# A cross-attention pass with its turns in another order and another split between two engines, and a second pass with other PSUM banks

**Trace summary.** How to read it: one execution, slowest core, us unless ns; L and a number is a source line. 1 busy time by engine, 2 the same in 40 slices (tenths; PEclk the granted TensorE clock), 3 DMA queues, 4 the chain that set the end, 5 groups by cost and what they waited for, 6 DMA issues and landing times.

```text
span 1639.3 us, 37082 instructions
## 1 busy us (share of the span) xinstructions
PE 1440.9 (88%) x15312; PEld 953.9 (58%) x15312; DVE 1096.5 (67%) x1593; ACT 1049.3 (64%) x1558; POOL 90.3 (6%) x84
## 2 busy tenths in 40 slices
PE   4888888499999689999999959999998999999959
PEld 2444444377777468443333337776776777776748
DVE  4678777600000311799999988888888888888842
ACT  4778777399998023566666647777676677776711
POOL 5211111000000000400000000000000000000000
PEclk8999999799999679999999979999999999999979
DMA  3244332666764416554444486676677566697530
GB/s 127 100 140 150 131 111 94 183 173 164 176 158 131 151 49 202 179 185 177 177 177 180 181 191 130 134 134 133 132 134 133 104 134 132 132 250 135 146 116 4
DMA packets 128459, 236.48 MB, mean 144 GB/s; under 512 B 8908, under 2 KB 113830, under 8 KB 128294
## 3 DMA queue, kind: packets, MB, share of 16 engines
q1 hardware_dynamic: 128294, 234.13, 54.2%
HBM read 155.98 MB, written 78.12 MB: 143 GB/s over the span
## 4 chain that ended last, share of the span: by engine, by line
PE 53%; DVE 16%; ACT 13%; issue 13%; DMA 3%; SPq 2%; POOL 0%; DVEq 0%; POOLq 0%; ACTq 0%
PE ps L635 52%; ACT ps L1032 6%; DVE v L1211 4%; DVE v L1325 4%; DVE W L1211 3%; ACT p L1069 3%; DMA W<-keys_hi 2%; DVE p L1211 1%; ACT W L1055 1%; SPq L359 1%; DVE W L1241 1%; ACT stage L1042 1%; DVE q_all L1211 1%; ACT p L1032 1%; ACT W L1069 0%
## 5 line engine op out<-in xcount | busy, mean ns | idle before, releaser
L1032 ACT ACTIVATE p<-ps 128x512 f16<-128x512 f32 (+1 forms) x490 | 327.8, 679 | 227.0 <-PE ps L635 224.6
L1211 DVE TENSOR_TENSOR p<-ps,p 128x512 f16<-128x512 f32 (+1 forms) x467 | 351.2, 752 | 64.7 <-ACT ps L1032 50.6
L635 PEld LDWEIGHTS ps<-q_all,W 128*128 128x128 f16 (+1 forms) x3544 | 230.9, 99 | 66.2 <-issue 16.6
L635 PE MATMUL ps<-q_all,W 128*128 128x128 f16 (+2 forms) x3544 | 263.9, 227 | 5.0 <-DMA W<-keys_hi 3.7
L1032 ACT ACTIVATE ps<-ps 128x512 f32<-128x512 f32 x392 | 233.7, 596 | 0.0
L635 PE MATMUL ps<-wv,ctxT_a_hi 128*128 128x512 f16 (+1 forms) x588 | 157.6, 350 | 34.3 <-DVE v L1211 32.0
L635 PE MATMUL ps<-W,q_all 128*128 128x448 f16 (+2 forms) x684 | 145.7, 363 | 42.5 <-DVE W L1241 31.3
L635 PE MATMUL ps<-v,p 128*128 128x130 f16 x3136 | 169.3, 206 | 4.7 <-DVE p L1211 3.7
L1275 DVE TENSOR_REDUCE small<-ps 128x1 f32<-128x896 f32 x140 | 152.0, 1086 | 9.4 <-PE ps L635 6.6
L635 PE MATMUL ps<-wv,ctxT_b 128*128 128x512 f16 (+1 forms) x588 | 155.4, 346 | 0.0
L1069 ACT CAST p<-ps 128x896 f16<-128x896 f32 x180 | 150.2, 935 | 6.9 <-PE ps L635 6.4
(11 more groups left out here) (223 smaller groups left out, 1698.0 us busy)
## 6 DMA issues: line engine op xcount, KB each, us to landing
W<-keys_hi SPq DMA_DIRECT2D x56, 896.0 KB, 14.8
W<-keys_low SPq DMA_DIRECT2D x28, 896.0 KB, 12.2
keys_hi<-p SPq DMA_DIRECT2D x75, 224.0 KB, 2.0
keys_low<-p SPq DMA_DIRECT2D x75, 224.0 KB, 1.9
keys_hi<-W SPq DMA_DIRECT2D x65, 224.0 KB, 2.0
keys_low<-W SPq DMA_DIRECT2D x65, 224.0 KB, 1.9
W<-values SPq DMA_DIRECT2D x14, 960.0 KB, 9.2
W<-in_L_ffn_W_dram SPq DMA_DIRECT2D x10, 1024.0 KB, 10.0
```

Source lines behind the costliest of these rows:

```text
L635: return pe.matmul(out_, lhsT, rhs, start=start, stop=stop, **kw)
L1032: return act.activation(out_, in_, ACT.Exp, scale=scale)
L1211: return dve.tensor_tensor(out_, a, b, op)
```

**Old kernel.**

| what | value |
|---|---|
| median of 3 runs | 1640.52 us (1638.06 to 1641.6) |
| the profiled execution, its own time | 1641.54 us |
| its span in the trace | 1639.3 us |
| TensorE (PE) busy | 1440.9 us, 88% |
| VectorE (DVE) busy | 1096.5 us, 67% |
| ScalarE (ACT) busy | 1049.3 us, 64% |
| mean granted TensorE clock | 0.957 |
| chain that ended last | PE 53%, DVE 16%, ACT 13%, issue 13% |

**Reference program.**

```python
def _L0_xattn_ref(x, y, ...):          # 16 heads of 16
    q, k, v = x @ Wq + bq, y @ Wk + bk, y @ Wv + bv      # split into heads
    attn = softmax(einsum('bnhd,bmhd->bhnm', q, k) * 16 ** -0.5)
    out = einsum('bhnm,bmhd->bnhd', attn, v)
    return relu(out @ W1 + b1) @ W2 + b2

def _L1_xattn_ref(x, context, ...):    # 16 heads of 64
    q, k, v = x @ Wq, context @ Wk, context @ Wv
    attn = softmax(einsum('bihd,bjhd->bhij', q, k) * 64 ** -0.5)
    return einsum('bhij,bjhd->bihd', attn, v) @ Wo + bo

x = x + _L0_xattn_ref(layernorm(x), ctx, ...)
x = x + _L0_attn_ref(layernorm(x), ...)
x = x + _L0_ffn_ref(layernorm(x), ...)
x = x + _L1_xattn_ref(layernorm(x), ctx, ...)
x = x + _L1_attn_ref(layernorm(x), ...)
x = x + _L1_ffn_ref(layernorm(x), ...)
```

**Change tried.** In the first attention's first pass the order of turns is written out by hand: per chunk 16 score turns with the two key projections, the transposes of the next chunk and the values of the chunk before set between them. Values go in four turns of two tiles (one of one tile) instead of two of four and three. `L0.every` goes from 8 to 3: of 16 score turns per chunk 5.33 instead of 2 are reduced directly by VectorE. VectorE merges a copy one turn after the turn that made it (before: two), and takes the low part of the keys one turn after their turn (before: in the turn itself).

In the second attention's second pass scores rotate through three banks (before: four) and value products through two (before: one). The cast of the values to float16 is ScalarE's for odd tiles and VectorE's for even ones (before: all VectorE's).

```diff
--- before.py
+++ after.py
@@ -174,7 +175,7 @@
         L0.k_parts = [W[:, 12736 + 448 * n:12736 + 448 * (n + 1)].bitcast(F16) for n in range(6)]
         L0.copied = [p16_flat[:, n * CLEN:(n + 1) * CLEN] for n in range(3)]
         L0.dram = dram("keys0_hi", (256, M)), dram("keys0_low", (256, M))
-        L0.every, L0.shift_rows = 8, slice(96, 128)
+        L0.every, L0.shift_rows = 3, slice(96, 128)
         L1.n, L1.dh, L1.hp, L1.inner = 1, 64, 2, 1024
         L1.wq, L1.wk = stage[:, 0:2048], stage[:, 2048:4096]
         L1.wv, L1.wo = stage[:, 0:2048], stage[:, 2048:4096]
@@ -186,7 +187,7 @@
         L1.dram = dram("keys1_hi", (1024, M)), dram("keys1_low", (1024, M))
         L1.every, L1.shift_rows = 2, slice(64, 96)
 
-        L0.low_after, L1.low_after = 0, 2
+        L0.low_after, L1.low_after = 1, 2
         for L in (L0, L1):
             L.nI = L.inner // P
             L.nB = NCH * L.nI
@@ -214,23 +215,39 @@
 
 
 
-        def turns_of(L):
-            turns = [("ab", 0, 0), ("lo", 0, 0)] if L is L0 else []
-            turns.append(("keys", 0, 0))
-            for b in range(L.nB):
-                c, i = b // L.nI, b % L.nI
-                if L is L0 and i == 0 and c + 1 < NCH:
-                    turns += [("ab", c + 1, 0), ("lo", c + 1, 0)]
-                if b + 1 < L.nB:
+
+
+        ORDER0 = ("keys1 max values ab lo max max max max max max max keys0 max values values max values "
+                  "max max max max max max").split()
+
+        def turns_of0():
+            turns = [("ab", 0, 0), ("lo", 0, 0), ("keys", 0, 0)]
+            for c in range(NCH + 1):
+                h = u = 0
+                for kind in ORDER0:
+                    if kind == "max" and c < NCH:
+                        turns.append(("max", c, h))
+                        h += 1
+                    elif kind == "keys1" and c < NCH:
+                        turns.append(("keys", 2 * c + 1, 0))
+                    elif kind == "keys0" and c + 1 < NCH:
+                        turns.append(("keys", 2 * (c + 1), 0))
+                    elif kind in ("ab", "lo") and c + 1 < NCH:
+                        turns.append((kind, c + 1, 0))
+                    elif kind == "values" and c:
+                        turns.append(("values", c - 1, u))
+                        u += 1
+            return turns
+
+        def turns_of1():
+            turns = [("keys", 0, 0)]
+            for b in range(L1.nB):
+                if b + 1 < L1.nB:
                     turns.append(("keys", b + 1, 0))
-                turns += [("max", c, i * L.hp + j) for j in range(L.hp)]
-                if L is L0 and i == 0 and c:
-                    turns += [("values", c - 1, 0), ("values", c - 1, 1)]
-            if L is L0:
-                turns += [("values", NCH - 1, 0), ("values", NCH - 1, 1)]
+                turns += [("max", b // L1.nI, b % L1.nI * 2 + j) for j in range(2)]
             return turns
 
-        TURNS = (turns_of(L0), turns_of(L1))
+        TURNS = (turns_of0(), turns_of1())
 
         def pairs_of(L):
             pairs, before, last = [], [], {}
@@ -287,7 +304,7 @@
             if kind == "keys":
                 return [(keys_low, L.k0 + n + 1)]
             if kind == "values":
-                return [(values0_out, 2 * n + h + 1)]
+                return [(values0_out, 4 * n + h + 1)]
             if is_direct(L, n, h):
                 return [(max_reduced, N_RED[L.n, n, h])]
             return [(max_copied, N_COP[L.n, n, h])]
@@ -298,7 +315,7 @@
 
         VW0 = L0.dh + 1
         VT0, VROW = H * VW0, CH * H * VW0 + 16
-        VPARTS = ((0, 4), (4, CH))
+        VPARTS = ((0, 2), (2, 4), (4, 6), (6, CH))
         v_out = spare.bitcast(F32)
         v_in = [W[:, 11200 + n * VROW:11200 + (n + 1) * VROW] for n in range(2)]
         values_dram = dram("values0", (NCH, P, VROW), F32)
@@ -307,7 +324,14 @@
 
         KW1 = [[W[:, o:o + 3584].bitcast(F16).rearrange("p (h k) -> p h k", h=8) for o in (7168 * n, 7168 * n + 3584)]
                for n in range(2)]
-        V1_BANK, O1_BANK = 4, 5
+
+        O1_BANK = 5
+
+        def s_bank(i):
+            return ps[:, i % 3, :]
+
+        def v_bank(i):
+            return ps[:, 3 + i % 2, 0:L1.gw]
 
         def n_scored1(g, t, j):
             return 2 * NT + (g * NT + t) * 2 + j + 1
@@ -394,9 +418,8 @@
                     sp.dma_start(KW0[c % 2][32 * r:32 * (r + 1), :, :], src).then_inc(ld_keys[c % 2], 16)
 
             def store_values(c):
-                for u, (a, b) in enumerate(VPARTS):
-                    own = slice(a * VT0, b * VT0 if u == 0 else VROW)
-                    sp.wait_ge(values0_out, 2 * c + u + 1)
+                for u, own in enumerate((slice(0, 4 * VT0), slice(4 * VT0, VROW))):
+                    sp.wait_ge(values0_out, 4 * c + 2 * u + 2)
                     sp.dma_start(values_dram[c, :, own], v_out[:, own]).then_inc(st_val[u], 16)
 
             def load_values0(c):
@@ -707,7 +730,7 @@
                 a, b = VPARTS[u]
                 for t in range(a, b):
                     k = c * CH + t
-                    ins = value_products(ps[:, 2 * slot + (t - a) // 2, (t - a) % 2 * L0.gw:((t - a) % 2 + 1) * L0.gw],
+                    ins = value_products(ps[:, 2 * slot, (t - a) * L0.gw:(t - a + 1) * L0.gw],
                                          slice(k * P, (k + 1) * P), slice(0, L0.gw))
                 ins.then_inc(values0_summed, 1)
 
@@ -801,9 +824,8 @@
 
             def score1(g, t, j):
                 i, n = (g * NT + t) * 2 + j, g * NCH + t // CH
-                bank = i % 4
-                if i >= 4:
-                    pe.wait_ge(low_made, i - 3)
+                if i >= 3:
+                    pe.wait_ge(low_made, i - 2)
                 if t % CH == 0 and j == 0:
                     pe.wait_ge(ld_keys[n % 2], 48 * (NCH // 2) + 48 * (n // 2 + 1))
                     if n == 1:
@@ -813,7 +835,7 @@
                 for k in range(4):
                     hh = 4 * j + k
                     qs = slice((8 * g + hh) * P, (8 * g + hh + 1) * P)
-                    o = ps[:, bank, k * P:(k + 1) * P]
+                    o = s_bank(i)[:, k * P:(k + 1) * P]
                     mm(o, both[:, hh, own], q_one[:, qs], True, False)
                     ins = mm(o, hi[:, hh, own], q_two[:, qs], False, True)
                 ins.then_inc(scored, 1)
@@ -842,9 +864,10 @@
                 for g in range(2):
                     for t in range(NT + 1):
                         if t < NT:
-                            if g or t:
-                                pe.wait_ge(values_made, g * NT + t)
-                            value_products(ps[:, V1_BANK, 0:L1.gw], slice(t * P, (t + 1) * P),
+                            i = g * NT + t
+                            if i >= 2:
+                                pe.wait_ge(values_made, i - 1)
+                            value_products(v_bank(i), slice(t * P, (t + 1) * P),
                                            slice(g * L1.gw, (g + 1) * L1.gw)).then_inc(values_summed, 1)
                             if g == 0 and t == 0:
                                 pe.wait_ge(q_placed, 2)
@@ -1105,13 +1128,19 @@
                 for g in range(2):
                     for t in range(NT):
                         i = g * NT + t
+                        if i % 2:
+                            act.wait_ge(values_summed, i + 1)
+                            if i >= 2:
+                                act.wait_ge(weighed, NT + i - 1)
+                            act.copy(v_tile(i)[:, :, 0:L1.dh],
+                                     v_bank(i).rearrange("p (h c) -> p h c", h=8)).then_inc(values_hi_act, 1)
                         for j in range(2):
-                            bank = (2 * i + j) % 4
+                            bank = s_bank(2 * i + j)
                             act.wait_ge(scored, n_scored1(g, t, j))
                             if i >= 2:
                                 act.wait_ge(weighed, NT + i - 1)
-                            exp(p_split(0, t % 2, j), ps[:, bank, :], 1.0 / VS)
-                            exp(ps[:, bank, :], ps[:, bank, :], 1.0 / VS).then_inc(exped, 1)
+                            exp(p_split(0, t % 2, j), bank, 1.0 / VS)
+                            exp(bank, bank, 1.0 / VS).then_inc(exped, 1)
 
             def copy_attT(n, dst, bank, value):
                 nb = -(-n // 4)
@@ -1276,8 +1305,8 @@
                                           ALU.max).then_inc(max_reduced, 1)
                     if 0 <= i - L.low_after < len(turns) and turns[i - L.low_after][0] == "keys":
                         keys_low_out(L, turns[i - L.low_after][1], PAIR[L.n][i - L.low_after])
-                    if i >= 2:
-                        kind, n, h = turns[i - 2]
+                    if i >= 1 and i - 1 < len(turns):
+                        kind, n, h = turns[i - 1]
                         if kind == "max" and (L.n, n, h) in N_MRG:
                             merge(L, n, h)
```

(27 more changed lines are left out.)

**Outcome.** Change in run time: -4.3%.

The changed kernel takes 1569.91 us (median of 4 runs, 1565.42 to 1572.02), the kernel before 1641.06 us beside it. The ratio is 0.9568, 95% interval 0.9548 to 0.9588: 71 us, or 4.3%, faster. The profiled execution took 1565.42 us, the lowest of the four.

A forecast was written before the change was run, and what follows sets the result against it. Stalls between engines, none saturated, bound the first attention's first pass; TensorE, waiting on the only value bank, paced the second attention's second pass. Savings of 21 and 31 us sum to 52: 1640.5 to 1588 us, range 1568 to 1610.

The forecast's parts named there:

- The forecast was 31 us: Second attention's second pass: all 196 turns at about 2.80 us instead of 2.96 save 31 us.
- the late one waited: Second attention's second pass: of value starts 3.15 and 2.77 us apart, the late one waited for VectorE's only-bank split.
- ScalarE's casts fall into its idle time: Second attention's second pass: the value casts given to ScalarE fall into its idle time; no separate size given.
- it should cost nothing: Second attention's second pass: a third score bank instead of a fourth needs a low part slightly earlier, at no cost.
- Forecast 21 us: First attention's first pass: chunks of 17.7 instead of about 19.2 us, 1.5 us saved in each of 14: 21 us.
- VectorE's load after the move of scores from ScalarE: First attention's first pass, per chunk: ScalarE loses 3.1 us, VectorE gains 1.5 plus some 0.3; floor becomes VectorE's 16.6 us.
- a guess at the stalls left over: First attention's first pass: spreading hides most stalls, not all, so a chunk takes 17.7 us over the 16.6 us floor.
- the danger: First attention's first pass: VectorE waits for ScalarE's copies, a chunk takes 21.5 us (+32 us); slower overall 0.04.
- two touched stages: The change touches the first attention's pass over the context (21 us) and the second attention's second pass (31 us).

**Why the prediction was right, and where it was too small.**

**The outcome and its main cause.** The change saves 71 us (1641.06 to 1569.91 us). Of that, 42.5 us lie in the second attention's second pass (607.1 to 564.5 us), and the second PSUM bank for value products makes all of it. With two value banks (and three score banks) and every cast on VectorE as before, the kernel took 1573.5 us and the pass 565.4 us. With one value bank (and four score banks) and the casts shared, it took 1615.0 us and the pass 611.1 us. Another 23 us come from the order of turns in the first attention's first pass, with the low part of the keys taken a turn later, and 4.7 us from an earlier merge in the second attention's first pass. The forecast was a gain of 52 us and a time of 1588 us, with a range of 1568 to 1610, so the time lies only 2 us inside the fast end.

**Second attention's second pass: the mechanism was right, the size was not.** The forecast was 31 us (a turn from 2.96 to 2.80 us), and it came to 42.5. The step that failed was the reading of two successive turns of 3.15 and 2.77 us, of which only "the late one waited" for the split of the value bank (the cast and the subtraction by which VectorE empties it). In the stretch read of the trace before, all four starts of value products stand 0.06 us behind the end of a split, the early ones too. The early ones waited as well: they come 0.78 to 0.80 us after the start of the weighing ahead of them, where 0.69 to 0.70 us is enough in the changed kernel. They show no idle time only because the weighing is drawn to a modelled end. What repeats is a circle of 5.93 us for two turns: values, scores, four exponentials on ScalarE, the low part of the last of them on VectorE, and behind that the split, for which the values of the turn after next wait. TensorE's own work in a turn is therefore not 2.77 us: with the wait gone, turns take 2.70 to 2.72 us in the mean. The pace that counts in a circle is its length divided by its turns; the idle time in the rows was 0.31 us for two turns, the loss by this reckoning 5.93 - 2 x 2.70 = 0.53 us. The Trainium skill (Perfetto Trace Analysis, Identifying the Most-Contended Engine) says that the busy share of matmuls is no good measure of the room that is left, because they are pipelined. From 1100 to 1200 us TensorE was busy for 94.56 of 100 us before, which left 5.4% to win; the regular turn became 8% shorter (2.97 to 2.72 us), so the trace agrees.

**The shared cast.** The forecast had ScalarE's casts fall into its idle time, which they do, but they bring nothing: with two value banks VectorE alone did all casts at 93.87 of 100 us busy and a mean turn of 2.70 us. Without the bank they brought nothing either, because only odd tiles were split sooner and two turns still took 5.97 us.

**Three score banks instead of four cost nothing that matters.** Between 1000 and 1440 us the changed kernel's TensorE waited once for a low part ahead of scores: 2.1 us at 1212 us, where the first group of eight heads ends. A second wait for a low part, 1.9 us, stands ahead of the last weighing of that group, and the kernel before had it too (1.85 us). So the forecast ("it should cost nothing") holds but for some 2 us.

**First attention's first pass: the size was right, the reason half right.** Forecast 21 us, measured 23. A chunk was said to go from 19.2 to 17.7 us; (305.0 - 281.7) / 14 makes it 1.7 us shorter, with VectorE 95% busy after. The forecast named the right cause of the stalls, the long value and key turns that stand together. But it worked its number from VectorE's load after the move of scores from ScalarE (16.6 us in a chunk) and a guess at the stalls left over, and that move gave no time, so that the size came out is in part luck. With the old split of scores and the new order the kernel took 1572.7 us and the pass ended at 284.3 us, like the changed one; with the new split and the old order it took 1588.4 us and the pass ended at 299.9 us, 5 us sooner than before and no more than equal passes differ from trace to trace. So the split raised VectorE's load (from 90 to 95% in the new order) and gave no time. What cost time was a chain around the key turns: TensorE's long turns stood together, ScalarE waited for the key products (42.5 us in 190), VectorE for ScalarE's high part of the keys (29.9 us), TensorE for VectorE's low part (23.1 us). In the changed kernel the same waits are 17.9, 6.3 and 2.4 us in 170, with the new order alone 6.3, 8.8 and 0.7 us, but with the new split in the old order 45.5, 17.4 and 21.5 us. With the low part back in its own turn the pass ended at 290.1 us, so that edit carries a part of the 23 us, some 5 to 10. The merge one turn earlier was not taken back in this pass. What the prediction named as the danger, VectorE waiting for ScalarE's copies, came to 0.9 us in 170. The Trainium skill (Perfetto Trace Analysis, Optimization Strategy) says that a kernel whose most loaded engine changes over time may gain from interleaving those regimes; the run with the order alone agrees, with 20.6 us (304.97 to 284.34 us).

**What was not forecast at all.** The prediction spoke of two touched stages. The merge sits in a function that both first passes call, and with it one turn earlier the second attention's first pass fell from 299.5 to 294.8 us; with two turns put back there alone it took 299.5 us again. In that run TensorE waited 3.1 us in 200 for the low part of the keys, behind which the merge stands in the changed kernel and ahead of which it stood before.

**Left open.** About 5 us of the difference between the two traces lie in the small blocks and the first attention's second pass, which the change does not touch. The seven traces with the changed kernel's code there differ by up to 3.7 us, so no cause is claimed for it.

**What to carry to other kernels.**

Follow a wait back until it meets itself. Here the instruction that frees a bank stood in VectorE's queue behind work that waits for ScalarE, which waits for TensorE, which waits for the bank. The circle's length divided by its turns was the pace, and a second buffer at the point that closes it was worth 42 us, where relieving VectorE was worth nothing. Before crediting a move of work between two engines, ask whether either was the limit; here neither of the two moves was worth time, while an order of turns was worth most of 23 us. And when an edit sits in a shared function, list all its callers before adding up.

**What the runs showed that was not expected.**

A matmul that starts right at its release may show no idle time at all: at 1112.10 us the value products began 0.06 us after the instruction that freed their bank, without a wait in the row, because TensorE's instruction ahead (1111.30, 0.86 us long) is drawn as still running.

A faster pass met its loads sooner. In the changed kernel TensorE waited once for the keys of the next chunk, timeline around 1407 us:

```profile
1406.74 1.45 PE L658 MATMUL ps<-q_all,W 128*128 128x128 f16 x16 [4.59 <-DMA W<-keys_hi]
```

This wait is 4.6 us in the changed kernel and 1.6 us in the kernel before (around 1476 us). It is 4.6 to 6.0 us in all six traces with two value banks, and 2.0 us in the one with a single bank and shared casts. Behind it the granted clock reads 0.61 from 1407 to 1409 us and 0.54 from 1409 to 1411 us, near the lower of its two levels (1.2 of 2.4 GHz), and 1.00 again after; before, behind the shorter wait, it stayed at 1.00. The 16 score products take 1.45 us here, and 1.06 us in a turn at 1.00. From start to start this turn takes 8.4 us, before 4.4. The loads of the last block's weights stand ahead of the key loads in the same queue from 1363 us on, timeline of that queue:

```profile
1380.81 1.49 SPq L383 DMA_DIRECT2D ctxT_b<-ffn_kernel_down_EFD_dram  x1
1382.54 1.35 SPq L441 DMA_DIRECT2D W<-keys_hi  x1
```

The wait comes once, and with it this turn gives back 4 us of the 47 that the shorter turns bring. The weights stand there in the kernel before too, from 1434 us on. That they cause the wait was not tried.
